# A six-layer local-attention transformer: MLP rows scaled on ScalarE, the root's guards moved into its refinement, and a new order of TensorE's work

**Trace summary.** How to read it: one execution, slowest core, us unless ns; L and a number is a source line. 1 busy time by engine, 2 the same in 40 slices (tenths; PEclk the granted TensorE clock), 3 DMA queues, 4 the chain that set the end, 5 groups by cost and what they waited for, 6 DMA issues and landing times.

```text
span 2482.2 us, 83657 instructions
## 1 busy us (share of the span) xinstructions
PE 2266.1 (91%) x36350; PEld 1536.8 (62%) x36446; DVE 1930.9 (78%) x4287; ACT 1256.9 (51%) x2304; POOL 1161.2 (47%) x855
## 2 busy tenths in 40 slices
PE   8989897888999999999999999989999999869885
PEld 4557554445667676766766676766667666645564
DVE  5742487789998989898988989898989988646712
ACT  3524153345656565656565556556565656325331
POOL 1037300036666556655656555655666555310064
PEclk7989898999999999999999999999999999879898
DMA  9012100010111211121110211111111111220012
GB/s 300 22 30 41 58 2 1 1 31 19 42 27 37 67 45 26 26 67 37 41 36 22 65 45 32 36 57 30 41 36 32 36 29 32 53 87 2 18 38 76
DMA packets 63736, 106.92 MB, mean 43 GB/s; under 512 B 11700, under 2 KB 48831, under 8 KB 56844
## 3 DMA queue, kind: packets, MB, share of 16 engines
q1 hardware_dynamic: 57626, 93.00, 13.2%
q0 software_dynamic: 4736, 8.29, 1.5%
q10 hardware_dynamic: 1010, 0.29, 0.1%
HBM read 42.55 MB, written 13.24 MB: 22 GB/s over the span
## 4 chain that ended last, share of the span: by engine, by line
PE 62%; DVE 17%; POOL 9%; issue 9%; ACT 2%; DMA 1%; SPq 0%; POOLq 0%; DVEq 0%; ACTq 0%
PE ps L2161 9%; PE ps L2264 6%; PE ps L2243 6%; POOL mem L2929 4%; PE ps L2182 4%; PE ps L2205 4%; PE ps L2170 4%; PE ps L2220 3%; PE ps L2323 3%; PE ps L2309 3%; PE ps L2300 2%; PE ps L1171 2%; POOL mem L2942 2%; PE ps L279 2%; PE ps L1655 2%
## 5 line engine op out<-in xcount | busy, mean ns | idle before, releaser
L2929 POOL TENSOR_TENSOR mem<-mem 128x512 f32<-128x512 f32 x384 | 572.6, 1498 | 568.4 <-DVE mem L2461 564.8
L2161 PE MATMUL ps<-mem 128*128 128x512 f32 x768 | 380.3, 607 | 10.2 <-DVE mem L2461 4.2
L2765 ACT ACTIVATE mem<-ps 128x512 f32<-128x512 f32 x384 | 222.5, 606 | 156.7 <-PE ps L2182 156.0
L2744 ACT ACTIVATE mem<-ps 128x512 f32<-128x512 f32 x384 | 221.0, 598 | 122.9 <-PE ps L2161 84.1
L2456 DVE TENSOR_TENSOR mem<-ps,mem 128x512 f32<-128x512 f32 x384 | 259.1, 675 | 11.8 <-ACT mem L2744 11.6
L2461 DVE TENSOR_TENSOR mem<-ps,mem 128x512 f32<-128x512 f32 x384 | 261.7, 681 | 0.0
L2182 PEld LDWEIGHTS ps<-mem 128*128 128x128 f32 x1536 | 184.6, 142 | 112.2 <-issue 95.7
L2243 PEld LDWEIGHTS ps<-mem 64*64 64x64 f32 x12288 | 195.1, 136 | 80.5 <-issue 77.0
L2468 DVE TENSOR_REDUCE mem<-mem 128x16 f32<-128x1024 f32 x192 | 232.3, 1210 | 0.0
L2942 POOL TENSOR_TENSOR mem<-mem 128x1024 f32<-128x1024 f32 x96 | 182.7, 1904 | 96.9 <-DVE mem L2530 96.9
L2182 PE MATMUL ps<-mem 128*128 128x128 f32 x1536 | 213.8, 276 | 4.1 <-POOL mem L2936 2.8
(11 more groups left out here) (304 smaller groups left out, 4158.6 us busy)
## 6 DMA issues: line engine op xcount, KB each, us to landing
mem<-mem SPq DMA_DIRECT2D x48, 768.0 KB, 5.8
mem<-in_Wqkv SPq DMA_DIRECT2D x6, 1536.0 KB, 6.7
mem<-mem SPq DMA_DIRECT2D x36, 256.0 KB, 3.5
y<-mem SPq DMA_DIRECT2D x8, 512.0 KB, 6.4
mem<-in_W12T SPq DMA_DIRECT2D x8, 512.0 KB, 7.6
mem<-y SPq DMA_DIRECT2D x16, 256.0 KB, 4.9
mem<-in_L3W SPq DMA_DIRECT2D x16, 256.0 KB, 5.3
mem<-in_L2Wo SPq DMA_DIRECT2D x6, 512.0 KB, 6.9
```

The lines of the kernel that those rows point to most:

```text
L2161: e.matmul(self.K.ps[:, o, :], self.columns(u, bb), self.K.l2[l % 2]["Wqkv"][:, 512 * i:512 * i + 512], start=True, stop=True, skip_group_ ...
L2765: e.activation(to, view(self.K.ps[:, self.FEATURE[i], :], "p (c q) -> p c q", c=4), ACT.Copy).then_inc(s("placed"), 1)
L2929: e.tensor_tensor(t1[:, cols], t1[:, cols], self.T2[:, cols], ALU.add).then_inc(s("rotated"), 1)
```

**Timings so far.**

| what | before |
|---|---|
| median of 3 runs (lowest, highest) | 2478.24 us (2477.98, 2493.84) |
| the profiled execution's own time | 2483.95 us |
| its span | 2482.2 us |
| mean granted TensorE clock | 0.958 of full speed |
| TensorE matmuls busy | 2266.1 us, 91% |
| VectorE busy | 1930.9 us, 78% |
| ScalarE busy | 1256.9 us, 51% |
| GpSimd busy | 1161.2 us, 47% |
| chain that ended last, by engine | PE 62%, DVE 17%, POOL 9%, issue 9%, ACT 2% |

**Computes.**

```python
def l2norm(t):
    return t / jnp.maximum(jnp.linalg.norm(t, axis=-1, keepdims=True), 1e-12)

def attn_layer(x, Wqkv, qs, ksc, Wo):
    q, k, v = jnp.split(x @ Wqkv, 3, -1)          # each split into 16 heads of 64
    q = l2norm(q) * qs
    k = l2norm(k) * ksc
    q = q * cos * scale + rotate_half(q) * sin * scale
    k = k * cos / scale + rotate_half(k) * sin / scale
    return local_attention(q, k, v) @ Wo          # softmax over this and the last window of 32

def ffn_layer(x, g, bln, W1, b1, W2, b2):
    mu = x.mean(-1, keepdims=True)
    var = ((x - mu) ** 2).mean(-1, keepdims=True)
    xn = (x - mu) / jnp.sqrt(var + 1e-05) * g + bln
    a, gate = jnp.split(xn @ W1 + b1, 2, -1)
    return a * jax.nn.gelu(gate, approximate=False) @ W2 + b2

for i in range(DEPTH):
    x = attn_layer(shift_tokens(x), Wqkv[i], q_scale[i], k_scale[i], Wo[i]) + x
    x = ffn_layer(shift_tokens(x), ln_g[i], ln_b[i], W1[i], b1[i], W2[i], b2[i]) + x
```

**Modification.** Four things are changed.

1. The MLP's normalisation `(x - mean) * rs` was one VectorE operation for each of 8 rows tiles. Now VectorE computes `-mean * rs` once (`v_centre`) and ScalarE scales and shifts the 8 tiles (`a_norm`).
2. TensorE turns these rows in step w = 2 (slots 5 and 6) and no longer in w = 1, and into banks 7 and 5 where it used 1 and 4.
3. The lower bound 1e-24 of the square sums and the 1e-5 of the variance had VectorE operations of their own. They are now taken inside the first step of the refinement, and in ScalarE's guess by a Relu with a bias and by biases of the Ln. The guess of the attention gets one more ScalarE operation for it.
4. In even steps TensorE does the scores of g ahead of the turn of the probabilities of g - 1, and in front of the scores the first rotation's projection (except at w = 6). ScalarE's order in odd steps is changed a little.

```diff
-    ... TURN = (1, 4)
+    ... TURN = (7, 5)
-    BESIDE_PE = {(1, 1): (("shift", 0),), (1, 4): (("turn", 0),), (1, 5): (("turn", 1),), ...
+    BESIDE_PE = {(1, 1): (("shift", 0),), (2, 5): (("turn", 0),), (2, 6): (("turn", 1),), ...
-    BESIDE_DVE = {(1, 0): (("stats", 0),), (1, 1): (("norm", 0),), ...
+    BESIDE_DVE = {(1, 0): (("stats", 0),), (1, 1): (("centre", 0),), ...
-    BESIDE_ACT = {... (1, 1): (("guess", 0),), (1, 2): (("turn", 0),), (1, 3): (("turn", 1),),
+    BESIDE_ACT = {... (1, 1): (("guess", 0),), (1, 4): (("norm", 0),), (2, 4): (("turn", 0),), (2, 5): (("turn", 1),),
@@ def tensor, even steps
             if half == 0:
+                if turned and w != 6:
+                    self.pe_rotate(e, g + 3, 0)
+                if this:
+                    self.pe_scores(e, g)
                 if last:
                     self.pe_turn_p(e, g - 1, 0)
                 if this:
                     self.pe_beside(e, hl, w, 0)
                 if last:
                     self.pe_turn_p(e, g - 1, 1)
                 if this:
-                    self.pe_scores(e, g)
+                    self.pe_beside(e, hl, w, 5)
+                if turned and w == 6:
+                    self.pe_rotate(e, g + 3, 0)
                 if turned:
-                    self.pe_rotate(e, g + 3, 0)
                     self.pe_rotate(e, g + 3, 1)
+                if this:
+                    self.pe_beside(e, hl, w, 6)
                 if last:
                     self.pe_weigh(e, g - 1)
@@ def v_rotate
         if i == 3:
-            e.wait_ge(*s.at("square_sums", 2 * r + 2))
-            e.tensor_scalar(self.ss[bb], self.ss[bb], 1e-24, None, ALU.max).then_inc(s("clamped"), 1)
             self.extra = chain(self.extra, self.v_root(e, r))
@@ def refine_root
-        t = v(e.tensor_tensor(tmp, y, a, ALU.mult))
+        t = v(e.scalar_tensor_tensor(tmp, a, least, y, guard, ALU.mult))
@@ def v_stats
-            v(e.bn_aggr(K.mv[:, 8 * bp + i, :], K.st[:, 8 * bp + i, :]))
-        e.wait_ge(v.sem, v.n)
-        e.tensor_scalar(K.va[:, c], K.mv[:, c, 1], 1e-5, None, ALU.add).then_inc(s("mlp_variance"), 1)
+            done = e.bn_aggr(K.mv[:, 8 * bp + i, :], K.st[:, 8 * bp + i, :])
+            if i == 7:
+                done.then_inc(s("mlp_variance"), 1)
-    def v_norm(self, e, f):
-        for i in range(8):
-            e.tensor_scalar(K.XN[:, i, :], K.XN[:, i, :], K.mv[:, j, 0:1], K.rs[:, j:j + 1], ALU.subtract,
-                            ALU.mult).then_inc(s("mlp_rows"), 1)
+    def v_centre(self, e, f):
+        e.scalar_tensor_tensor(K.rt[:, c], K.mv[:, c, 0], -1.0, K.rs[:, c], ALU.mult, ALU.mult).then_inc(self.s("centred"), 1)
@@ def scalar, odd steps
+                if placed:
+                    self.a_by_feature(e, g + 2, 1)
                 if turned:
                     self.a_rotate(e, g + 3, 2)
                     self.a_rotate(e, g + 3, 3)
-                if placed:
-                    self.a_by_feature(e, g + 2, 1)
                 if this:
                     self.a_beside(e, hl, w, 2)
-                if more:
-                    self.a_values(e, u + 1, 3)
                 if placed:
                     self.a_by_feature(e, g + 2, 2)
                 if this:
                     self.a_beside(e, hl, w, 3)
                 if placed:
                     self.a_by_feature(e, g + 2, 3)
+                if more:
+                    self.a_values(e, u + 1, 3)
+                if this:
+                    self.a_beside(e, hl, w, 4)
@@ def a_guess
-        e.wait_ge(*s.at("clamped", r + 1))
+        e.wait_ge(*s.at("square_sums", 2 * r + 2))
-        a(e.activation(self.sr[z], self.ss[z], ACT.Ln, scale=64.0 / 9))
+        a(e.activation(self.sr[z], self.ss[z], ACT.Relu, bias=guards[:, 0:1]))
+        e.wait_ge(a.sem, a.n)
+        a(e.activation(self.sr[z], self.sr[z], ACT.Ln, bias=guards[:, 1:2], scale=64.0 / 9))
@@
+    def a_norm(self, e, f):
+        K, s, bp = self.K, self.s, f % 2
+        e.wait_ge(*s.at("centred", f + 3))
+        for i in range(8):
+            j = 8 * bp + i
+            e.activation(K.XN[:, i, :], K.XN[:, i, :], ACT.Identity, bias=K.rt[:, j:j + 1], scale=K.rs[:, j:j + 1]
+                         ).then_inc(s("mlp_rows"), 1)
```

More of the change, by code:

```diff
@@ L121, in __init__ @@
         self.hm4 = words(4)
+        self.guards = words(3)
         self.iota8 = words(E)
@@ L298, in __init__ @@
         self.delta = Delta(K, "delta", K.late)
-        self.ends = [(K.s["first_cleared"], 4), (K.s["tau_scaled"], 1)]
+        self.ends = [(K.s["first_cleared"], 7), (K.s["tau_scaled"], 1)]
     def sync(self, e):
@@ L351, in gpsimd @@
         e.memset(K.zeros, 0.0).then_inc(K.s["first_cleared"], 1)
+        for i, guard in enumerate((-1e-24, 64.0 / 9 * 1e-24, 64.0 / 9 * 1e-5)):
+            e.memset(K.guards[:, i:i + 1], guard).then_inc(K.s["first_cleared"], 1)
     def vector(self, e):
@@ L1926 @@
     ROTATE, FEATURE, VALUES, SCORES = (1, 0, 2, 5), (7, 3, 1, 0), (3, 1, 6, 6), (3, 2)
-    TURN_P, WEIGH, PROJECT, TURN_X, SHIFT, TURN = (6, 4), (4, 6), 6, (1, 5), 7, (1, 4)
+    TURN_P, WEIGH, PROJECT, TURN_X, SHIFT, TURN = (6, 4), (4, 6), 6, (1, 5), 7, (7, 5)
     GATES, UP, DOWN = (4, 7, 0, 4, 6, 7), (7, 3, 5, 5, 7, 4), (7, 0)
-    BESIDE_PE = {(1, 1): (("shift", 0),), (1, 4): (("turn", 0),), (1, 5): (("turn", 1),), (2, 2): (("gates", 0),),
+    BESIDE_PE = {(1, 1): (("shift", 0),), (2, 5): (("turn", 0),), (2, 6): (("turn", 1),), (2, 2): (("gates", 0),),
                  (2, 4): (("up", 0),), (3, 3): (("up", 1), ("up", 2)), (3, 6): (("down", 0),), (4, 1): (("turn_x", 0),),
@@ L1932 @@
                  (5, 4): (("down", 1),), (6, 0): (("turn_x", 1),)}
-    BESIDE_DVE = {(1, 0): (("stats", 0),), (1, 1): (("norm", 0),), (3, 0): (("gate", 0),), (4, 0): (("down", 0),),
+    BESIDE_DVE = {(1, 0): (("stats", 0),), (1, 1): (("centre", 0),), (3, 0): (("gate", 0),), (4, 0): (("down", 0),),
                   (5, 0): (("gate", 1),), (5, 2): (("down", 1),)}
-    BESIDE_ACT = {(1, 0): (("shift", 0),), (1, 1): (("guess", 0),), (1, 2): (("turn", 0),), (1, 3): (("turn", 1),),
+    BESIDE_ACT = {(1, 0): (("shift", 0),), (1, 1): (("guess", 0),), (1, 4): (("norm", 0),), (2, 4): (("turn", 0),), (2, 5): (("turn", 1),),
                   (2, 2): (("gelu", 0),), (4, 1): (("turn_x", 0),), (4, 3): (("gelu", 1),), (6, 0): (("turn_x", 1),)}
     BESIDE_POOL = {(0, 0): (("kept", 0),), (4, 1): (("tables", 0),)}
-    TOTALS = dict(cleared=5, kept=32, kept_late=32, x_normed=NT, x_centred=2, x_turned=2 * NF, x_cols=4 * NF, tables=6 * DEPTH, qk=4 * NG, squared=4 * NG,
-                  clamped=NG, guessed=NG, mlp_variance=NF, mlp_guessed=NF,
+    TOTALS = dict(cleared=5, kept=32, kept_late=32, x_normed=NT, centred=2 + NF, x_turned=2 * NF, x_cols=4 * NF, tables=6 * DEPTH, qk=4 * NG, squared=4 * NG,
+                  guessed=NG, mlp_variance=NF, mlp_guessed=NF,
                   rotated_half=4 * NG, rotated=4 * NG, square_sums=2 * NG, q_unit=NG, k_unit=NG, by_feature=4 * NG,
@@ L2395, in vector @@
         self.v_stats(e, f)
-        self.v_norm(e, f)
+        self.v_centre(e, f)
         self.next.v_start(e)
@@ L2429, in x_centre_steps @@
         e.wait_ge(v.sem, n)
-        e.scalar_tensor_tensor(K.rt[:, c], K.mv[:, c, 0], -1.0, K.rs[:, c], ALU.mult, ALU.mult).then_inc(s("x_centred"), 1)
+        e.scalar_tensor_tensor(K.rt[:, c], K.mv[:, c, 0], -1.0, K.rs[:, c], ALU.mult, ALU.mult).then_inc(s("centred"), 1)
         yield
@@ L2436, in v_beside @@
                 self.v_stats(e, f)
-            elif what == "norm":
-                self.v_norm(e, f)
+            elif what == "centre":
+                self.v_centre(e, f)
             elif what == "gate":
@@ L2470, in v_rotate, with refine_root @@
         if i == 3:
-            e.wait_ge(*s.at("square_sums", 2 * r + 2))
-            e.tensor_scalar(self.ss[bb], self.ss[bb], 1e-24, None, ALU.max).then_inc(s("clamped"), 1)
             self.extra = chain(self.extra, self.v_root(e, r))
-    def refine_root(self, e, y, a, tmp):
+    def refine_root(self, e, y, a, tmp, least, guard):
         v = self.K.v
-        t = v(e.tensor_tensor(tmp, y, a, ALU.mult))
+        t = v(e.scalar_tensor_tensor(tmp, a, least, y, guard, ALU.mult))
         yield
@@ L2492, in v_root @@
         e.wait_ge(*self.s.at("guessed", r + 1))
-        for _ in self.refine_root(e, self.sr[z], self.ss[z], self.stmp[z]):
+        for _ in self.refine_root(e, self.sr[z], self.ss[z], self.stmp[z], 1e-24, ALU.max):
             self.unit_root = self.K.v.n
@@ L2563, in v_mlp_root @@
         e.wait_ge(*self.s.at("mlp_guessed", f + 1))
-        for _ in self.refine_root(e, K.rs[:, c], K.va[:, c], K.rt[:, c]):
+        for _ in self.refine_root(e, K.rs[:, c], K.mv[:, c, 1], K.rt[:, c], 1e-5, ALU.add):
             self.mlp_root = K.v.n
             yield
-    def v_norm(self, e, f):
-        K, s, bp = self.K, self.s, f % 2
+    def v_centre(self, e, f):
+        K, bp = self.K, f % 2
+        c = slice(8 * bp, 8 * bp + 8)
```

(21 more changed lines are left out.)

**Effect.** The edit cost 0.68% of the run time.

The changed kernel took 2497.4 us (median of 20 runs, 2481.96 to 2516.57), the kernel before beside it 2482.26 us (20 runs, 2471.36 to 2494.97). The ratio is 1.0068, with a 95% interval of 1.0046 to 1.0089: 0.7% slower, where 2462 us had been forecast. The profiled execution took 2504.89 us, a span of 2503.1 us at a mean granted clock of 0.955.

The account below looks back on a forecast made before the run. The prediction took TensorE to bound the transformer. It took at most 45 us of waits off and put 29 us of new ones on, 16 us saved: 2462 us, between 2438 and 2486 us.

Parts of the forecast that it names:

- Removing the wait for the normalised rows: TensorE before the MLP's turns: turning the rows a step later removes about 24 of 30.5 us of waiting for VectorE.
- Removing the wait for the softmax: TensorE before the turn of the probabilities: scores put ahead hide GpSimd's softmax, removing another 21 us.
- The new waits: TensorE in the 48 even steps: waits for keys, turned probabilities and late banks add 29 us.
- for ScalarE's copies of the keys: Scores in even steps: one projection covers the 0.94 us copy, leaving up to 0.4 us each; 10 us counted of 19.
- before the weighing, for the turned probabilities: Weighing in even steps: behind one projection about 0.3 us of wait for VectorE's 0.68 us copy stays, 14 us in all.
- for VectorE: the scores' bank, the queries' scaling: Even steps: VectorE copies before reading the scores and so gives their banks back later; 5 us counted.
- strongest other side: Even steps: third projection's bank about 0.5 us late, 24 us instead of 5, other waits in full: 33 us more, 2495 us.
- VectorE's relief: VectorE loses the bound, 0.75 us a step, and row scaling, 2.7 us a half layer; counted as nothing, a cushion.

**Why the prediction was wrong.**

The prediction took 45 us off TensorE's waits, put 29 us of new ones on, and forecast 2462 us, 16 us less. The kernel got slower by 15 us, 2482.3 to 2497.4.

A half layer is eight steps, w = 0 to 7. In a step TensorE scores its windows, turns (transposes) the probabilities of the step before and multiplies them with the values, which is called the weighing; between these stand projections for later steps.

**The main cause is the new order of work: TensorE's scores ahead of the turned probabilities in even steps, with ScalarE's order that goes with it.** With that order undone and everything else of the change kept, the kernel took 2448.1 us, 49 us less than the changed one. Put into the kernel before by itself it made it 61 us slower (2542.5 us, ratio 1.0266, interval 1.0233 to 1.0298). The other parts are good: the lower bounds moved into the refinement gave 17 us alone (2464.6 us), and together with the rows on ScalarE and the later turn 34 us; the rows and the turn were not run by themselves.

What TensorE did from the first odd step's scores to the last's, in the profiled executions (gaps under 0.15 us left out):

| us | before | changed | changed, order undone |
|---|---|---|---|
| the stretch | 1592.5 | 1612.2 | 1561.5 |
| waits for another engine | 48.5 | 47.3 | 33.8 |
| gaps under "issue" | 19.1 | 29.7 | 15.7 |
| TensorE busy | 1519.5 | 1528.5 | 1507.9 |
| of it, clock not granted | 10.6 | 17.1 | 8.5 |

The forecast was of waits alone: 16 us fewer. They came out 1 us fewer, and the gaps and the longer busy time, for which the sum had no term, made the kernel slower. Against the kernel with the order undone the busy time grew by 21 us, of which the clock explains 9; where the other 12 come from stays open.

**Removing the wait for the normalised rows, about 24 us: right in mechanism and size.** The 30.5 us fell to 6.7 us, all but 0.5 us of it in the last half layer.

**Removing the wait for the softmax, 21 us: removed, but the step was judged over all even steps.** The 21.6 us (560 to 2240 us) lay in w = 2 (13.7) and w = 0 (6.6) and hardly in w = 4 (0.9) and w = 6 (0.4). In these two the new order had nothing to hide and could only cost. Sorting one row of waits by step would have shown it.

**The new waits, 29 us: this is the step that failed.** In the profile they come to about 43 us, as much as was taken off:

| new wait of TensorE | counted | in the profile |
|---|---|---|
| for ScalarE's copies of the keys (scores, and a projection into the freed bank) | 10 | 11.6 + 6.0 |
| before the weighing, for the turned probabilities | 14 | 3.2 - 2.3 |
| for VectorE: the scores' bank, the queries' scaling | 5 | (8.9 - 1.9) + (9.1 - 0.4) + 1.0 - 0.6 |
| first projection for x's columns at w = 6 | none | 9.2 - 0.7 |

Three terms were too small and one too large. The prediction let one projection stand ahead of the scores in all 48 even steps, but the change leaves it behind them at w = 6: there the scores met ScalarE's copy bare, 0.97 us in each of 12 steps (11.6 us), and the projection that follows waited for x's columns, 0.92 us in each of ten (9.2 us). That last wait was not seen: turning x had stood ahead of the scores, which covered ScalarE's copy, and now only one turn does. The allowance of 5 us for VectorE's lateness was three times too small: its instructions come in a fixed order, so its 2.99 us before the copy pushed the scores' reading 1.7 us back. Before the weighing hardly anything came of the 14 us: the gap there is 0.2 us at w = 4 and w = 0, 4.2 us in all with those too short for the list.

The prediction had named a strongest other side, the late bank with the other waits in full, and put 2495 us on it, 2 us from what was measured. That nearness is luck: it wanted 24 us for the bank, where 8.9 us were measured, and 19 us before the weighing, and it had neither the gaps nor the clock. It gave a slowdown by over 1% a chance of 0.09, and the range ended at 2486.

That VectorE's place is not the root is shown by the changed kernel with one edit, VectorE reading the first scores ahead of its copy of the turned probabilities: its idle time before the copy fell from 114.3 to 5.5 us, and TensorE's waits for the scores' bank and the queries from 18.0 to 1.9, and the weighing waited 23.1 us for the copy instead; 2502.9 us, no gain. What the old order gave was distance: scores and two projections between the turn and the weighing that needs it, and both turns between the last keys and the scores. The new one has one projection in each place, and at w = 6 none ahead of the scores. The Trainium skill says of the queues in "PSUM — Partial Sum Buffer", Engine vs sequencer instructions, that those of ScalarE, VectorE and GpSimd are strictly first in, first out. By that rule ready scores can't pass a copy that waits, and the 2.99 us agree.

**The gaps inside TensorE's runs were not in the sum: 11 us more.** The rows under "issue" at the weighing look like the wait that the prediction had put there, 14 us, and are not: 20.3 of the 20.7 us lie behind the first of its 128 matmuls.
**VectorE's relief, counted as nothing: worth 17 us.** With the lower bounds alone moved, the wait for the rows fell from 30.5 to 18.5 us, while that for the softmax stayed (25.6 us), in an execution 17 us faster than that kernel's median. How the 17 us split is not shown, as the listed waits account for only part of it.

**The clock was not in the sum.** In the profiled executions the time at the 1.2 GHz level between 600 and 2100 us cost 15.3 us instead of 5.1, as the clock fell seven times instead of three, each time in a gap of 1.3 to 2.0 us under "issue" or up to 1.3 us behind it; with the order undone it fell three times (3.5 us), the third at the very end of the stretch, with the lower bounds alone moved not once. The profiled execution overstates this: over all runs the mean granted clock was 0.9567 for the changed kernel (20 runs) and 0.9586 for the one before (40 runs), 0.0019 of 2480 us or about 5 of the 15 us. The page "TensorE: Matmul & The Clock Gate" of the Trainium skill (Part 1, What's actually happening) has it that "the default state is throttled, and activity releases the throttle"; the falls at the gaps agree with that. That the gaps are the cause of the falls rests on where they lie, before and after; no run changed the clock by itself.

**What the two halves of the order do to each other.** With the old order put back in TensorE alone the kernel took 2478.3 us, not 2448, because ScalarE's new order copies the last values behind the keys and so holds the bank of the turn, 33 us of wait. With it put back in ScalarE alone it took 2506.9 us. So TensorE's order carries the loss, and ScalarE's is a loss only beside TensorE's old one; it can't be undone by half.

**What to carry to other kernels.**

Before moving work ahead of a wait, list for each step where the wait really is, and for both neighbours of the moved piece what it had been covering: an order that hides one late producer uncovers the next, and an engine with a fixed order then passes its own idle time on. Put the swap only into the steps that wait, and measure even those: here the swap in the one step that waited most for the softmax took that wait from 29.3 to 7.7 us and gained nothing that can be told from no change. Orders of two engines that share banks belong together, and are tested and undone together. And look where in a run an idle time lies before it is called a wait: a gap in the middle of 128 equal matmuls waits for no other engine's result.

**What was not expected of the hardware.**

A small operation behind a long one on whose result it waits can be dear. The bound of the square sums, 128x32 numbers, took 752 ns in the mean of the kernel before, 1200 to 1500 us, and from 182 to 1798 ns over its span, where the refinement's operations of the same shape took 0.18 to 0.21 us. Folded into an operation that was there anyway it costs nothing visible on VectorE, and on ScalarE 0.32 us for one more operation and 0.09 us for the Ln, which took 322 ns with its new bias and 231 ns without.

ScalarE took 492 ns for a row tile of 128x128 that VectorE had scaled in 339 ns. That it was still a gain to move it is not shown by itself: with the later turn it is in the 34 us, of which the lower bounds alone gave 17.

Executions of one kernel spread by over 1%, and most of that goes with the clock: among the 20 of the changed kernel the fastest (2482.0 us) had a mean granted clock of 0.963, the slowest (2516.6 us) 0.949, and a fitted line gives 24 us for each 0.01.
